# Row maxima of the attention scores: two block transposes and a maximum over SBUF replaced by two transposing maxima that read PSUM

## The chip, the cores and the metric

One core of a Trainium2 chip runs the whole program. The metric is the device time of one launch in microseconds (us), median of several runs.

## What is computed

The input x has 64 sequences of 64 tokens with 128 features. Every sequence passes first through a decoder layer (self-attention, cross-attention with a context, a feed-forward block), and then through a mixed block: two attention mixers weighted by a router, and two of eight experts chosen by a second router. Cut to what matters here:

```python
# four attentions in all: self, cross, and the M = 2 mixers; 16 heads of 8 features
scores = einsum('bhqd,bhkd->bhqk', q, k) / sqrt(8)
scores = where(mask == 0, -1e9, scores)          # the first two only
attn = softmax(scores, axis=-1)
out = einsum('bhqk,bhkd->bhqd', attn, v)
...
x = x + decoder_layer(layernorm(x), ctx)
x = x + mixed_block(layernorm(x))
```

The softmax is the place of the change: before the exponential a maximum over the keys is subtracted from the scores.

## The kernel before, in words

The 64 sequences are worked on in groups of 8 (GB = 8, 512 tokens). Two groups, called s = 0 and s = 1, are in flight, and a loop of NIT = 4 iterations goes over them. Each group has four attentions ("cores" in the code, the table CORES on line 34: group and attention number a), so an iteration has 8 of them. An attention is cut into 4 pairs of sequences: NP = 32 pairs in an iteration, 128 in the program.

The order of the work is one list, made by `schedule()` (lines 75 to 234), and every engine walks through the same list and does those units that are its own. For a pair n the units are:

- S, twice (c = 0 and c = 1, one for each sequence of the pair). TensorE writes the scores of one sequence into half of the PSUM slot psS[n % 3], 128 x 512: the partitions hold 2 x 64 keys (two head groups g), the columns 8 heads x 64 queries (line 1174; lines 1177 and 1180 add the masks of self- and cross-attention). VectorE then takes the 32 x 32 blocks of this half apart (S_, lines 914 to 925). `dve.transpose` turns each block, so that queries lie on partitions and keys in the free dimension, and writes the half into the SBUF tile `tr`. After the second half one `tensor_reduce` takes the maximum over each 32 keys of all 1024 columns of `tr` and writes `rmax`, 128 x 32.
- T. TensorE turns `rmax` into psT (line 1188); VectorE takes the maximum over the two remaining key blocks in two instructions (m2, line 942); GpSimd spreads it to `dd` (line 625).
- N. VectorE inverts the softmax sums of an earlier pair (rd, line 949) and scales its outputs (on, line 954).
- O. TensorE turns `on` into psT (line 1217), ScalarE copies it to o2 (line 722).
- H. TensorE adds minus the maxima to the scores in PSUM (line 1193), ScalarE takes the exponential into `pr` (line 711).
- W. TensorE multiplies `pr` by the values with a column of ones appended (16 matmuls of 36 columns, line 1205, the records say x16 for eight matmuls in the program since each of float32 counts twice), and writes over the front of the same PSUM slot.

`period()` (line 143) sets the order of one period, in which pair n+1 gets its scores while pair n is finished: T(n), N(n-1), a side unit, S(c=0, n+1), O(n-1), H(n), a side unit, S(c=1, n+1), a side unit, W(n), a side unit; then T(n+1) opens the next period. Side units are the projections, layer norms, feed-forward and expert matmuls, which fill the time between. So on TensorE the instruction just ahead of T(n+1) is W(n), or a side unit behind it, and T(n+1) waits for the semaphore `maxed` of pair n+1. On VectorE the side units stand between the two halves of S, and between S and T. All engines run their instructions in order.

Stages without pairs ("gaps", line 132) hold norms and experts only.

Of the kernel before, what the change touches and what calls it, by code (L numbers as in the profile page):

```python
# [7 lines left out]
AX = mybir.AxisListType  # L8
# [4 lines left out]
P = 128  # L13
B, S, D = 64, 64, 128
# [22 lines left out]
NP = NPAIR * len(CORES)  # L37
NSLOT = 3
# [213 lines left out]
def build(nc, x, ctx_in, mask_sa, mask_ca, w, out):  # L252
# [8 lines left out]
    with ExitStack() as stack:  # L261
        def sb(name, shape, dt=F32):
            return stack.enter_context(nc.sbuf_tensor(name, shape, dt))

        def sbs(name, shape, dt=F32, n=NS):

            return [sb(f"{name}_{i}", shape, dt) for i in range(n)]

        def sem(name, per_step):

            s = Signal(stack.enter_context(nc.semaphore(name)), per_step, int(per_step > 0))
            if per_step:
                primed.append(s.sem)
            return s

        def sems(name, per_step):
            return [sem(f"{name}_{i}", per_step) for i in range(NS)]
# [70 lines left out]
        kst = sbs("kst", [P, GB, 2, S])  # L348
        vb = sbs("vb", [P, GB, 2, HALF, VW], n=3)
        o2 = sbs("o2", [P, GB, S])  # L350
        tr = sb("tr", [P, 2 * 512])
        rmax = sb("rmax", [P, 2, 32])
        m2 = sb("m2", [64, 2, 32], BF16)
        dd = sb("dd", [64, 2, 512], BF16)
# [5 lines left out]
        psS = [stack.enter_context(nc.psum_tensor(f"psS{i}", [P, 1024], F32)) for i in range(NSLOT)]  # L360
# [20 lines left out]
        QD = 16 * HALF  # L381
        qd_first, qd_second = sem("qd_first", len(SPREAD)), sem("qd_second", len(SPREAD))
        qd_in = sems("qd_in", QD * len(CORES) // 2)
        scored, turned, maxed = sem("scored", 2 * NP), sem("turned", 2 * NP), sem("maxed", NP)
        max_t, max_q, max_d = sem("max_t", NP), sem("max_q", 2 * NP), sem("max_d", NP)
        shifted, exped, pved = sem("shifted", NP), sem("exped", NP), sem("pved", NP)
        inverted, normed = sem("inverted", NP), sem("normed", 2 * NP)
# [19 lines left out]
        def done(it, signal, n):  # L407

            return signal.sem, signal.at(it, max(n, 0))
# [363 lines left out]
        def _(dve):  # L773
# [140 lines left out]
            def S_(it, c, n):  # L914

                dve.wait_ge(*done(it, scored, 2 * n + c + 1))
                if c == 0:
                    dve.wait_ge(*done(it, maxed, n))
                dve.transpose(tr[:, 512 * c:512 * c + 512], psS[n % NSLOT][:, 512 * c:512 * c + 512])\  # L919
                    .then_inc(turned.sem, 1)  # L920
                if c == 1:
                    dve.wait_ge(*done(it, turned, 2 * n + 2))
                    dve.wait_ge(*done(it, max_t, n - 1))
                    dve.tensor_reduce(rmax[:, n % 2, :], tr[:, :].rearrange("p (c k) -> p c k", k=32), axis=AX.X,  # L924
                                      op=ALU.max).then_inc(maxed.sem, 1)

            def spread_(it, s, a):

# [144 lines left out]
            def late_(it, s, _):  # L1073
                dve.wait_ge(late_in.sem, N_LATE)

            mine = {"late": late_, "stats": stats_, "shift": shift, "norm": norm_, "spread": spread_, "q": q, "k": k_,
                    "S": S_, "T": T_, "N": N_, "wo": wo_, "fo": fo, "mix": mix, "mean": mean, "logits": logits,
                    "probs": probs, "select": select, "init": init, "eo": eo}
            with dve.Fori(0, NIT) as it:
# [10 lines left out]
        def _(pe):  # L1090
# [91 lines left out]
                last.then_inc(scored.sem, 1)  # L1182

            def T_(it, _, n, outputs):
                pe.wait_ge(*done(it, maxed, n + 1))
                pe.wait_ge(*done(it, o_sb, 2 * outputs))
                pe.wait_ge(*done(it, max_q, 2 * n))
                pe.transpose(psT[0:32, 256:384], rmax[:, n % 2, :], ident[:, :]).then_inc(max_t.sem, 1)  # L1188
# [89 lines left out]
            with pe.Fori(0, NIT) as it:  # L1278
                maxima = outputs = 0
                for place, (unit, s, arg, _) in enumerate(order):  # L1280
                    if unit == "S":
                        S_(it, s, arg, uses.after[place])
                    elif unit == "T":
                        T_(it, s, arg, outputs)
                        maxima = arg + 1
                    elif unit == "O":
                        O_(it, s, arg, maxima)
                        outputs = arg + 1
                    elif unit in mine:
                        mine[unit](it, s, arg)  # L1290
# [34 lines left out]
```

## Time and profile before

| what | value |
|---|---|
| runs (us) | 1507.64, 1525.15, 1537.11 |
| median (us) | 1525.15 |
| span of the profiled execution (us) | 1515.0 |
| mean granted TensorE clock | 0.886 of full |
| TensorE matmul busy | 1303.5 us, 86% |
| VectorE busy | 913.4 us, 60% |
| ScalarE, GpSimd busy | 33%, 21% |

The profiled execution leaves a span, from its first to its last instruction. No separate device time of that execution is at hand, so what lies around the span is only known as the distance from 1515.0 to the median of the runs, 10.2 us, and the three runs lie 29 us apart. In the tables of the profile PE is the matmul side of TensorE and PEld its weight loads, DVE is VectorE, ACT is ScalarE, POOL is GpSimd. In a timeline row the first number is the start in us, the second the length in us of the merged instructions, and the bracket tells how long the engine sat idle before it and what released it.

### The profile page before, as it was taken

The numbers are of one execution on the slowest core, as the hardware profiler recorded it, in microseconds if no ns is written. First come the engines' busy times: TensorE is split into PE (matmuls) and PEld (weight loads), VectorE is DVE, ScalarE is ACT, GpSimd is POOL, SyncE is SP. The second block draws the span as 40 slices with busy tenths as digits, with TensorE's granted clock in tenths as the row PEclk, the third lists the DMA queues.
The fourth block names the chain that finished last, engine by engine and source line by source line (L and its number), as shares of the span: only waits on it lengthen the run. The fifth ranks groups of instructions, "written<-read, shape, count | busy, mean of one in ns | idle before, by whom it ended". The sixth has DMA issues, their size and how long they took to land.

```text
span 1515.0 us, 20694 instructions
## 1 busy us (share of the span) xinstructions
PE 1303.5 (86%) x6063; PEld 771.2 (51%) x6063; DVE 913.4 (60%) x2528; ACT 498.9 (33%) x879; POOL 314.6 (21%) x292
## 2 busy tenths in 40 slices
PE   1889988988898897888988998898889999788898
PEld 0444455555554454554654445545555445545566
DVE  1566656775567636876566555676556654577653
ACT  0333233334342233333433223333434213333252
POOL 4123222110123213111022222211112321221100
PEclk9999798899999779898999669888999967989899
DMA  4100001000100001000000000100010000010000
GB/s 131 36 8 4 4 8 32 8 8 1 37 8 4 5 1 35 12 8 1 15 23 8 4 4 8 32 8 8 1 37 8 4 4 1 12 28 15 1 1 14
DMA packets 33896, 22.17 MB, mean 15 GB/s; under 512 B 9200, under 2 KB 29424, under 8 KB 33776
## 3 DMA queue, kind: packets, MB, share of 16 engines
q1 hardware_dynamic: 33776, 20.70, 5.3%
q8 instruction: 59, 0.97, 0.3%
q14 instruction: 61, 0.50, 0.1%
HBM read 11.51 MB, written 2.36 MB: 9 GB/s over the span
## 4 chain that ended last, share of the span: by engine, by line
PE 57%; DVE 20%; issue 14%; POOL 3%; SPq 2%; ACT 2%; DMA 1%; DVEq 0%; POOLq 0%; ACTq 0%
PE psS L1174 13%; PE psS L1205 10%; DVE rmax L924 4%; PE psS L1263 4%; PE psS L1193 4%; PE psS L1269 4%; DVE tr L919 3%; PE psT L1217 3%; PE psG L1149 2%; PE psS L1244 2%; PE psG L1226 2%; DVE on L954 2%; PE psT L1188 2%; PE psS L1180 2%; DVE rd L949 2%
## 5 line engine op out<-in xcount | busy, mean ns | idle before, releaser
L1174 PE MATMUL psS<-qd,kst 128*128 128x512 f32 x512 | 330.8, 733 | 16.4 <-DVE qd L932 6.3
L1205 PEld LDWEIGHTS psS<-vb,pr 128*128 128x128 f32 x2048 | 270.7, 210 | 51.5 <-issue 28.2
L625 POOL TENSOR_TENSOR dd<-heads_eq,m 64x512 bf16<-64x512 bf16 x128 | 132.6, 1036 | 758.6 <-DVE m L942 758.6
L919 DVE STREAM_TRANSPOSE tr<-psS 128x512 f32<-128x512 f32 x256 | 183.2, 716 | 157.4 <-PE psS L1180 71.8
L1205 PE MATMUL psS<-vb,pr 128*128 128x36 f32 x2048 | 272.5, 293 | 4.0 <-ACT pr L711 3.8
L722 ACT ACTIVATE o<-psT 64x128 f32<-64x128 f32 x256 | 68.8, 269 | 500.3 <-PE psT L1217 497.2
L924 DVE TENSOR_REDUCE rmax<-tr 128x32 f32<-128x1024 f32 x128 | 156.1, 1220 | 4.4
L711 ACT ACTIVATE pr<-psS 128x1024 f32<-128x1024 f32 x128 | 131.1, 1025 | 27.0 <-PE psS L1193 25.0
L1069 DVE SCALAR_TENSOR_TENSOR acc<-psS,wsel,acc 128x128 f32<-128x128 f32 x252 | 70.8, 344 | 103.1 <-PE psS L1269 103.0
L1269 PEld LDWEIGHTS psS<-e,eht 128*128 128x128 f32 x1008 | 120.9, 193 | 22.6 <-issue 21.0
L1174 PEld LDWEIGHTS psS<-qd,kst 128*128 128x128 f32 x512 | 90.3, 219 | 65.3 <-issue 50.7
L1269 PE MATMUL psS<-e,eht 128*128 128x128 f32 x1008 | 123.1, 276 | 0.0
L1263 PE MATMUL psS<-ft,e 128*128 128x512 f32 x226 | 115.3, 627 | 6.8 <-issue 5.5
L942 DVE TENSOR_REDUCE m<-psT 32x32 bf16<-32x64 f32 x256 | 54.5, 213 | 102.4 <-PE psT L1188 98.4
L755 ACT ACTIVATE eht<-psS 128x512 f32<-128x512 f32 x113 | 66.8, 597 | 118.0 <-PE psS L1263 117.8
L1217 PE MATMUL psT<-ident,on 128*64 128x128 f32 x256 | 58.6, 317 | 49.3 <-DVE on L954 48.1
L1193 PE MATMUL psS<-dd,spread 64*128 64x512 bf16 x256 | 93.3, 451 | 3.6 <-POOL dd L625 3.6
L1217 PEld LDWEIGHTS psT<-ident,on 128*64 128x64 f32 x256 | 20.5, 120 | 132.6 <-issue 132.6
L954 DVE TENSOR_TENSOR on<-psS,rd 64x128 f32<-64x128 f32 x256 | 74.0, 289 | 8.5
L1263 PEld LDWEIGHTS psS<-ft,e 128*128 128x128 f32 x226 | 40.9, 200 | 43.5 <-issue 43.5
L949 DVE RECIPROCAL rd<-psS 128x32 f32<-128x32 f32 x128 | 45.7, 357 | 25.3 <-PE psS L1205 21.6
L595 POOL TENSOR_TENSOR rs<-rs,mhalf_pow 128x4 f32<-128x4 f32 x32 | 32.4, 1013 | 129.9 <-DVE rs L851 129.9
(171 smaller groups left out, 1421.4 us busy)
## 6 DMA issues: line engine op xcount, KB each, us to landing
qd<-qt SPq DMA_DIRECT2D x160, 32.0 KB, 2.0
xt<-in_x SPq DMA_DIRECT2D x9, 256.0 KB, 3.1
ct<-in_ctx SPq DMA_DIRECT2D x9, 256.0 KB, 3.4
pm_int<-in_mask_Bx1x1xS_if SPq DMA_DIRECT2D x9, 256.0 KB, 3.6
out<-acc SPq DMA_DIRECT2D x9, 256.0 KB, 2.3
qd<-qt SPq DMA_DIRECT2D x96, 16.0 KB, 1.8
e<-in_L_ffn_fw SPq DMA_DIRECT2D x1, 1024.0 KB, 5.8
w<-in_L_xattn_ff_w SPq DMA_DIRECT2D x2, 256.0 KB, 5.0
```

Source lines behind the costliest of these rows:

```text
L625: pool.tensor_tensor(out=dd[:, n % 2, :].rearrange("p (c q) -> p c q", q=32), in0=heads_eq[:, :].unsqueeze(2).broadcast_to([64, 16, 32]), ...
L711: act.activation(pr[:, n % 2, :, :].rearrange("p b c -> p (b c)"), psS[n % NSLOT][:, :], ACT.Exp, scale=SCALE).then_inc(exped.sem, 1)
L919: dve.transpose(tr[:, 512 * c:512 * c + 512], psS[n % NSLOT][:, 512 * c:512 * c + 512])\
L924: dve.tensor_reduce(rmax[:, n % 2, :], tr[:, :].rearrange("p (c k) -> p c k", k=32), axis=AX.X, op=ALU.max).then_inc(maxed.sem, 1)
L949: dve.reciprocal(rd[:, n % 2, :], o[:, :, :, DK]).then_inc(inverted.sem, 1)
L954: dve.tensor_tensor(out=on[r, n % 2, :, :].rearrange("p b (c d) -> p (b c) d", d=DK), in0=o[r, :, jj, 0:DK], in1=rd[r, n % 2, :].rearrange ...
L1174: last = pe.matmul(dst, kst[k % 2][:, b, :, :].rearrange("p g k -> p (g k)"), qd[k % 2][:, :, S * b:S * b + S], start=True, stop=a > 1)
L1193: last = pe.matmul(psS[n % NSLOT][:, 512 * c:512 * c + 512], spread[:, c, :], dd[:, n % 2, :], start=False, stop=True, skip_group_check=True)
L1205: last = pe.matmul(psS[n % NSLOT][:, VB * c + 36 * t:VB * c + 36 * t + 36], pr[:, n % 2, c, P * t:P * t + P], vb[k % 3][:, 2 * i + c, :, 2 ...
L1217: last = pe.transpose(psT[0:64, P * c:P * c + P], on[:, n % 2, c, :], ident[:, :])
L1263: pe.matmul(dst, e1[:, e, c, :], ft[s][5][:, :], start=True, stop=True).then_inc(sem_, 1)
L1269: last = pe.matmul(dst[:, P * t:P * t + P], eht[:, e % 2, c, P * t:P * t + P], e2[:, e, c, :], start=c == 0, stop=c == NC - 1)
```

## The change

Per pair, VectorE's two block transposes into `tr` and the one maximum over `tr` are replaced by two maxima. Each reads its half of the scores straight from PSUM with `apply_transpose=True`: the 32 x 32 blocks are turned on the way in, and the maximum over 32 keys of each block column goes into 16 of the 32 columns of `rmax`. The semaphore `turned` is gone; `maxed` counts two per pair instead of one, and TensorE's T waits for the second. The first half no longer waits for `maxed` of the pair before (there is no `tr` to protect), but, as the second half does, for `max_t` of pair n-2, since `rmax` has two buffers. `tr` shrinks to the 256 columns that the setup uses.

```diff
-        tr = sb("tr", [P, 2 * 512])
+        tr = sb("tr", [P, 2 * D])
...
-        scored, turned, maxed = sem("scored", 2 * NP), sem("turned", 2 * NP), sem("maxed", NP)
+        scored, maxed = sem("scored", 2 * NP), sem("maxed", 2 * NP)
...
             def S_(it, c, n):
 
                 dve.wait_ge(*done(it, scored, 2 * n + c + 1))
-                if c == 0:
-                    dve.wait_ge(*done(it, maxed, n))
-                dve.transpose(tr[:, 512 * c:512 * c + 512], psS[n % NSLOT][:, 512 * c:512 * c + 512])\
-                    .then_inc(turned.sem, 1)
-                if c == 1:
-                    dve.wait_ge(*done(it, turned, 2 * n + 2))
-                    dve.wait_ge(*done(it, max_t, n - 1))
-                    dve.tensor_reduce(rmax[:, n % 2, :], tr[:, :].rearrange("p (c k) -> p c k", k=32), axis=AX.X,
-                                      op=ALU.max).then_inc(maxed.sem, 1)
+                dve.wait_ge(*done(it, max_t, n - 1))
+                dve.tensor_reduce(rmax[:, n % 2, 16 * c:16 * c + 16],
+                                  psS[n % NSLOT][:, 512 * c:512 * c + 512].rearrange("p (c k) -> p c k", k=32),
+                                  axis=AX.X, op=ALU.max, apply_transpose=True).then_inc(maxed.sem, 1)
...
             def T_(it, _, n, outputs):
-                pe.wait_ge(*done(it, maxed, n + 1))
+                pe.wait_ge(*done(it, maxed, 2 * n + 2))
```

VectorE, pair 1 of the first attention of an iteration, kernel before (names with _1 belong to group 1, xt is its input, st and mv its norm's statistics; psS1 is the PSUM slot of the pair):

```order
L919 STREAM_TRANSPOSE tr<-psS1 128x512 [waits maxed,scored]
L844 BN_STATS st_1<-xt_1 128x6 [waits x_in_1]
L844 BN_STATS st_1<-xt_1 128x6 x3
L848 BN_AGGR mv_1<-st_1 128x2 [waits stats_1]
...
L919 STREAM_TRANSPOSE tr<-psS1 128x512 [waits scored]
L924 TENSOR_REDUCE rmax<-tr 128x32 [waits max_t,turned]
```

VectorE, the same place after the change:

```order
L918 TENSOR_REDUCE rmax<-psS1 128x16 [waits max_t,scored]
L844 BN_STATS st_1<-xt_1 128x6 [waits x_in_1]
L844 BN_STATS st_1<-xt_1 128x6 x3
L848 BN_AGGR mv_1<-st_1 128x2 [waits stats_1]
...
L918 TENSOR_REDUCE rmax<-psS1 128x16 [waits max_t,scored]
```

A row stands for a row at the same place, and the third instruction of the pair is gone; no other instruction of VectorE moves. TensorE's, ScalarE's and GpSimd's lists have the same rows in the same order.

## Rows read from the trace of the kernel before

**Rows 1.** The page: busy time by engine, and the chain that ended last
```profile
PE 1303.5 (86%) x6063; PEld 771.2 (51%) x6063; DVE 913.4 (60%) x2528; ACT 498.9 (33%) x879; POOL 314.6 (21%) x292
...
PE 57%; DVE 20%; issue 14%; POOL 3%; SPq 2%; ACT 2%; DMA 1%; DVEq 0%; POOLq 0%; ACTq 0%
PE psS L1174 13%; PE psS L1205 10%; DVE rmax L924 4%; PE psS L1263 4%; PE psS L1193 4%; PE psS L1269 4%; DVE tr L919 3%; PE psT L1217 3%; PE psG L1149 2%; PE psS L1244 2%; PE psG L1226 2%; DVE on L954 2%; PE psT L1188 2%; PE psS L1180 2%; D
```
**Rows 2.** What TensorE's matmul side waited for: us in total, times, longest us
```profile
PE psT L1217 <- DVE on L954: 48.1, 67, 0.9
PE psS L1132 <- DVE hat L878: 31.4, 12, 4.3
...
PE psT L1188 <- DVE rmax L924: 22.6, 50, 1.6
```
**Rows 3.** Groups of VectorE's instructions: busy us, mean ns of one | idle before
```profile
L919 DVE STREAM_TRANSPOSE tr<-psS 128x512 f32<-128x512 f32 x256 | 183.2, 716 | 157.4 <-PE psS L1180 71.8 <-PE psS L1177 48.2 <-PE psS L1174 32.6
L924 DVE TENSOR_REDUCE rmax<-tr 128x32 f32<-128x1024 f32 x128 | 156.1, 1220 | 4.4
...
L949 DVE RECIPROCAL rd<-psS 128x32 f32<-128x32 f32 x128 | 45.7, 357 | 25.3 <-PE psS L1205 21.6
...
L989 DVE TENSOR_REDUCE nsum<-ft 128x8 f32<-128x512 f32 x16 | 10.9, 682 | 0.2
...
L867 DVE RECIPROCAL rs<-rs 128x4 f32<-128x4 f32 x24 | 4.3, 178 | 1.8 <-DVE rs L865 1.1
```
**Rows 4.** Timeline of a pair of cross-attention in which T waited
```profile
850.43 0.38 PE L1180 MATMUL psS<-ones_row,pm_bias 1*128 1x512 bf16 x1
850.74 1.86 PEld L1205 LDWEIGHTS psS<-vb,pr 128*128 128x128 f32 x16 [0.23 <-issue]
850.75 1.98 PE L1205 MATMUL psS<-vb,pr 128*128 128x36 f32 x16
850.85 0.72 DVE L919 STREAM_TRANSPOSE tr<-psS 128x512 f32<-128x512 f32 x1 [1.11 <-PE psS L1180]
851.60 1.22 DVE L924 TENSOR_REDUCE rmax<-tr 128x32 f32<-128x1024 f32 x1
...
852.88 0.28 PE L1188 MATMUL psT<-ident,rmax 128*32 128x128 f32 x1 [0.16 <-DVE rmax L924]
```
**Rows 5.** Timeline of a pair in which T did not wait
```profile
287.02 1.22 DVE L924 TENSOR_REDUCE rmax<-tr 128x32 f32<-128x1024 f32 x1
...
287.41 1.87 PE L1205 MATMUL psS<-vb,pr 128*128 128x36 f32 x16
...
289.12 0.28 PE L1188 MATMUL psT<-ident,rmax 128*32 128x128 f32 x1
```
**Rows 6.** Timeline of TensorE: first and last of the eight longest waits of T
```profile
80.96 0.28 PE L1188 MATMUL psT<-ident,rmax 128*32 128x128 f32 x1 [1.61 <-DVE rmax L924]
...
1344.19 0.29 PE L1188 MATMUL psT<-ident,rmax 128*32 128x128 f32 x1 [1.44 <-DVE rmax L924]
```
**Rows 7.** Timeline of a pair at the lower clock
```profile
859.38 3.63 PE L1205 MATMUL psS<-vb,pr 128*128 128x36 f32 x16
...
860.24 1.22 DVE L924 TENSOR_REDUCE rmax<-tr 128x32 f32<-128x1024 f32 x1
...
862.82 0.41 PE L1188 MATMUL psT<-ident,rmax 128*32 128x128 f32 x1
```
**Rows 8.** Busy us (count) by stretch, granted clock: two like pairs, then around two falls
```profile
812.80:820.30 7.50, 6.65 (x35) 3.86 (x35) 4.71 (x9) 1.56 (x3) 1.03 (x1) 1.00 0.00 0
842.90:852.90 10.00, 9.84 (x36) 4.98 (x36) 4.71 (x9) 1.57 (x3) 1.04 (x1) 0.66 0.01 2
...
249.70:259.70 10.00, 7.44 (x39) 4.14 (x38) 8.33 (x28) 2.59 (x6) 2.48 (x3) 1.00 0.02 3
259.70:269.90 10.20, 9.47 (x28) 5.21 (x29) 7.75 (x27) 1.64 (x4) 2.63 (x3) 0.50 0.00 0
...
1335.10:1345.10 10.00, 7.63 (x43) 4.62 (x42) 8.36 (x27) 3.04 (x7) 2.04 (x2) 1.00 0.03 6
1345.10:1358.70 13.60, 12.87 (x34) 6.23 (x34) 9.53 (x33) 3.13 (x6) 3.08 (x3) 0.50 0.00 0
```

## The prediction

> **What bounds the kernel now.** I read the page first. TensorE's matmul side is busy 1303.5 of 1515.0 us, 86%, VectorE 60% [rows 1]. The chain that ended last is TensorE for 57%, and VectorE for 20%, of which the maximum (line 924) is 4% and the block transpose (line 919) 3% [rows 1]. Taken alone this says that some 113 us of the time go through the two operations that the change touches (7.5%). That is not what can be won: a chain names the late one of two arrivals, and not how close the other was. So the second view is that of TensorE's own waits. T, the instruction that needs `rmax`, sat idle for the maximum 50 times, for 22.6 us together, 1.6 us at the longest [rows 2]. Two larger waits stand beside it: `on` (48.1 us, 67 times) and the norms' `hat` (31.4 us, 12 times) [rows 2]. The reader is to see that the bound is TensorE, and that VectorE matters only where T stands waiting.
>
> The third view is the timeline of single pairs. In the common case, W(n) and the second half of the scores end together and W runs for some 2 us while VectorE transposes (0.72 us) and takes the maximum (1.22 us). T starts 0.16 us after the last matmul of W, and 2.13 us after W's start (852.88 against 850.75) [rows 4]. Where the maximum was early, T starts 1.71 us after W's start (289.12 against 287.41) [rows 5]: it is drawn into the tail of W, and W itself is recorded as 1.87 us instead of 1.98. So a recorded wait of 0.16 us costs 2.13 - 1.71 = 0.42 us, that is, each wait costs 0.27 us more than its record. At the lower clock W takes 3.63 us, the maximum ends 1.36 us before T starts, and nothing is waited for [rows 7].
>
> **The change, part by part.**
>
> Removed per pair: two transposes of 716 ns and one maximum over 1024 columns of 1220 ns, 2652 ns [rows 3]. Added: two maxima over 512 columns read through the transposing front end from PSUM. The trace has no such instruction. From below: an ordinary maximum (sum) over 128x512 takes 682 ns [rows 3], and a fused one can't do with less passes. From above, nearest: if the engine turned the blocks in one pass and reduced in another, 716 + 682 = 1398 ns. Far above: an operation whose rate is not one element per cycle, such as the reciprocal, 357 ns for 32 elements and 178 ns for 4 [rows 3], 179 / 28 = 6.4 ns an element, so 178 + 508 x 6.4 = 3.4 us for 512. I take 0.72 us, the row of the transpose, which has the same source, the same shape and the same turning of blocks, and differs only in what it writes.
>
> A rule bears on this choice. The Trainium skill, Vector Engine (DVE) Microarchitecture Reference, section 3.8, has the block transposition in front of the arithmetic, "Pipelined to sustain one element per cycle per lane", and lets it be set under any operation. By it the fused maximum is one pass and costs what the transpose costs, against the two passes of my nearer upper bound; by the rule the sum below is 31.6 us, by two passes some 26. That transposing and reducing can be one is shown by no run here, only the 716 ns of the transpose alone.
>
> VectorE's busy time falls by 128 x (2652 - 1440) = 155 us. By itself this is worth nothing: VectorE is idle 40% of the time, and I cost it at zero except at T. The path is different: from the landing of the second scores to `maxed` it is now 0.72 + 0.03 + 1.22 = 1.97 us [rows 4], and will be 0.72. T's release comes 1.24 us earlier in each of the 128 pairs (1.25 less rounding). What takes the place of the wait is TensorE's own queue: T can't start before 1.71 us after W's start, and in the pair of rows 4 its release would come at about 851.6, 0.8 us before that.
>
> Sum over the waits: 50 waits of 22.6 us together [rows 2], plus 50 x 0.27 = 13.5 for the tails, 36.1 us. Eight of them are longer than what the change can give, four of 1.6 and four of 1.44 us [rows 6]: VectorE has a norm or a mask step between the halves, so that the second half is late as well. They cost 1.6 + 0.27 and 1.44 + 0.27, and give back only 1.24 each: 4 x 0.65 + 4 x 0.47 = 4.5 us less. That leaves 31.6 us, call it 32. The other 78 pairs give nothing; TensorE was busy with W or a side unit, or at the lower clock.
>
> Behind T all moves up with it. m2, rd and `on` are a chain that begins at T and keeps its length, so the 48.1 us of waits for `on` [rows 2] stay. The waits for `hat` lie mostly in the stages without pairs and stay. The first half now waits for `max_t` of pair n-2, which is more than a period old: nothing. Nothing is queued behind a new wait. `tr` costs no time.
>
> The clock. The mean granted clock is 0.886, so the lower level (1.2 GHz, 0.50 in the rows) held for 22.8% of the span, 346 us. What it costs comes from two like pairs: 7.5 us at full clock, 10.0 us with a mean of 0.66, that is with 6.8 us at the lower level [rows 8]: 2.5 / 6.8, about 0.36 us lost per us. All in all 125 us. In all four iterations the clock falls 1.4 or 0.9 us behind the 1.44 us wait of T, after 10 us in which PE was busy for 7.4 to 7.6, and stays low for 10.2 to 13.6 us [rows 8]. If the shorter wait kept the clock up there, it would be worth (2 x 10.2 + 2 x 13.6) x 0.36 = 17 us. If it only shifts where the falls come, nothing, or as much the other way: a fall stands also behind a stretch that was busy as any (the pair of 842.9). Bounds -17 and +17, I take 5 us of gain, since the closed waits make the matmuls denser.
>
> Total: 32 + 5 = 37 us. Against the profiled span that is 1515.0 to 1478; against the median of the runs, 1525.15 to 1488.
>
> **The rivals.**
>
> A, part of it comes back. The fused maximum takes two passes (1.40 us), and then T's release is only 0.56 us earlier: the waits of 0.16 us still go whole (0.42 each), the eight long ones give 0.56 in place of 1.24, less 5.4 us, together 26. Or the clock falls 15 us more often. Either way or both, a gain of some 10 to 22 us, 1509. For it: TensorE is 86% busy and its clock moved the three runs of the same kernel 29 us apart. Against it: the transposes' own rate.
>
> B, the clock comes back with it: 32 us and the 17 us of the four falls, and a few more in other pairs, 1525 - 57 = 1468. For it: the falls stand at the same place in all four iterations, right behind the longest wait of T. Against: at 842.9 and at other places the clock falls in the middle of dense work.
>
> C, slower: the transposing maximum isn't pipelined at one element per cycle. The point from which it decides is 1.97 us for one, the length of the present way. At 3.4 us, the reciprocal's rate, `maxed` comes 1.45 us later in each pair: 50 x 1.45 = 72 us where T already waits, and in the other 78 pairs the slack of 0.9 us (rows 5: 288.24 to 289.12) to 1.4 us [rows 7] leaves some 0.3 us, 23 us. Together 95 us, 1620; VectorE would be at 913 - 339 + 870 = 1444 us, near the bound itself. For it: no row of this trace shows the instruction. Against it: both its halves, transpose and reduce, run at one element per cycle here.
>
> D, nothing comes of it: T is early and the wait turns up at another instruction of TensorE, H or O. Time 1522. Against it: GpSimd's `dd` and VectorE's `on` both begin at T. This has little.
>
> **How the numbers follow.** The forecast (its own range 1476 to 1502) 0.50; A 0.27; B 0.13; D 0.04; C 0.03, and 0.03 for a clock that comes out worse by over 35 us. About 2% (1494.6) is what a measurement of this kernel tells from no change. Of the forecast 0.42 lies below that, all of B and a small part of A (0.03): 0.58 faster. Slower by over 2% is C and half of the last, and the far side of A's clock: 0.05. The rest, 0.37, is within 2%. The range runs from B's side to no change: 1458 to 1525.
>
> **What would show it.** The profile after should have two maxima of about 0.72 us per pair from PSUM and no transposes, VectorE near 758 us. The wait of T for `rmax` should be a few us in eight places, T should follow W's start by 1.71 us at full clock, and the wait for `on` should be as it was, near 48 us. VectorE's share of the chain falls to some 13%. The step on the clock is right if the mean granted clock is 0.89 to 0.90 and the falls behind the second long wait are gone. A maximum of over 1.2 us, a new wait at O or H, or a mean clock below 0.87 would make the prediction wrong.

## The result and the profile after

The changed kernel takes 1420.35 us (median of 4 runs, 1397.76 to 1426.83) against 1530.12 us before (the three runs shown above and a fourth of 1535.08): a ratio of 0.926, with a 95% interval of 0.913 to 0.939. The ratio is taken from the faster executions of each kernel, so it is not exactly 1420.35 / 1530.12. That is a gain of 110 us, three times the 37 us that were forecast, and outside the stated range of 1458 to 1525. The profiled execution has a span of 1425.1 us and a time of 1426.83, so 1.7 us lie around the span. The spans fell by 90 us, 1515.0 to 1425.1, and this is what the traces can explain. The medians lie 110 us apart and the profiled spans 90, since single executions of one kernel differ by 29 us (1507.64 to 1537.11 before, 1397.76 to 1426.83 after).

The page after, busy time, the chain, and the new instruction's group, against [rows 1, 3]:

```profile
PE 1226.4 (86%) x6063; PEld 747.0 (52%) x6063; DVE 755.9 (53%) x2400; ACT 498.5 (35%) x879; POOL 318.8 (22%) x292
...
PE 62%; issue 15%; DVE 13%; POOL 4%; ACT 2%; SPq 2%; DMA 1%; DVEq 0%; POOLq 0%; ACTq 0%
...
L918 DVE TRANSPOSE_TENSOR_REDUCE rmax<-psS 128x16 f32<-128x512 f32 x256 | 183.3, 716 | 115.7 <-PE psS L1172 38.6
```

The new instruction takes 716 ns, to the nanosecond what the transpose took, and VectorE is down from 913.4 to 755.9 us, 157 us less (155 were forecast). Its share of the chain is 13%, as forecast. But TensorE lost 77 us of busy time with the same 6063 matmuls. A wait that goes away doesn't make a matmul shorter: this is the first sign that something else moved.

What TensorE's matmul side waited for, after the change, against [rows 2]:

```profile
PE psT L1212 <- DVE on L949: 53.5, 84, 0.8
...
PE psT L1183 <- DVE rmax L918: 4.4, 8, 0.6
```

T's waits fell from 22.6 us in 50 places to 4.4 in 8. Other waits grew by part of that: the one for `on` from 48.1 us in 67 places to 53.5 in 84, and that of H for GpSimd's `dd`, before and after:

```profile
PE psS L1193 <- POOL dd L625: 3.6, 5, 0.8
PE psS L1188 <- POOL dd L625: 6.2, 8, 0.9
```

A pair after the change, against [rows 4]:

```profile
828.89 0.39 PE L1175 MATMUL psS<-ones_row,pm_bias 1*128 1x512 bf16 x1
...
829.21 1.98 PE L1200 MATMUL psS<-vb,pr 128*128 128x36 f32 x16
829.32 0.72 DVE L918 TRANSPOSE_TENSOR_REDUCE rmax<-psS 128x16 f32<-128x512 f32 x1 [2.57 <-PE psS L1175]
...
831.02 0.28 PE L1183 MATMUL psT<-ident,rmax 128*32 128x128 f32 x1
```

`rmax` is ready 0.83 us behind W's start, and T starts 1.81 us behind it (1.70 in the pair before, 824.05 against 822.35), with no wait. 1.81 is the common distance after the change in self- and cross-attention, where it was 2.13 before. What the whole period gained shows in two T's that follow each other at full clock, before and then after:

```profile
812.80 0.28 PE L1188 MATMUL psT<-ident,rmax 128*32 128x128 f32 x1 [0.16 <-DVE rmax L924]
820.35 0.29 PE L1188 MATMUL psT<-ident,rmax 128*32 128x128 f32 x1 [0.16 <-DVE rmax L924]
```
```profile
774.15 0.28 PE L1183 MATMUL psT<-ident,rmax 128*32 128x128 f32 x1
781.27 0.28 PE L1183 MATMUL psT<-ident,rmax 128*32 128x128 f32 x1
```

The period is 7.12 us in place of 7.55, 0.43 us less.

The rest is in the clock. Its mean rose from 0.886 to 0.927: 346 us at the lower level became 210. Busy time by stretch tells where. The columns are the stretch and its length, busy us and count of PE, PEld, DVE, ACT and POOL, then the granted clock (1.00 is 2.4 GHz, 0.50 is 1.2), the DMA's share and GB/s. First the kernel before, the masked half (T of pair 0 to T of pair 15: self- and cross-attention) in iterations 1, 2 and 4, then the mixers (pairs 16 to 31) in iterations 1 and 4:

```profile
64.00:191.30 127.30, 116.02 (x512) 61.93 (x512) 83.31 (x190) 37.75 (x71) 34.90 (x29) 0.88 0.02 5
418.80:550.00 131.20, 120.44 (x512) 63.36 (x512) 83.32 (x190) 37.75 (x71) 34.90 (x29) 0.84 0.02 5
...
1139.90:1277.20 137.30, 128.11 (x512) 67.25 (x512) 83.31 (x190) 37.71 (x71) 34.88 (x29) 0.79 0.02 4
244.30:355.00 110.70, 93.59 (x457) 55.88 (x458) 84.12 (x228) 37.76 (x71) 19.56 (x19) 0.92 0.04 8
...
1330.20:1446.70 116.50, 101.40 (x458) 58.53 (x458) 84.11 (x228) 37.74 (x71) 19.57 (x19) 0.85 0.03 8
```

After the change, masked half in iterations 1 and 2, mixers in iteration 2:

```profile
65.10:177.10 112.00, 101.68 (x512) 56.37 (x511) 63.65 (x175) 37.89 (x71) 35.87 (x29) 0.98 0.02 6
404.50:515.00 110.50, 100.11 (x513) 55.72 (x511) 63.71 (x175) 37.89 (x71) 36.26 (x29) 1.00 0.02 6
...
567.40:680.90 113.50, 101.27 (x458) 60.00 (x457) 66.15 (x213) 38.02 (x71) 19.57 (x19) 0.83 0.03 8
```

The masked half is at full clock in three iterations of four, where before it spent 31 to 58 us of each at half. The mixers went the other way. Time at the lower clock is twice the length times one minus the clock (with more digits of the clock than the rows show). Summed over the four iterations: masked 178 us before and 3 after, mixers 113 before and 150 after.

### The profile page after: what moved, and what is told of

It reads as the page before. It is cut to its first block, busy times and chain, and to the rows that moved or that the text cites. A ratio compares the mean times of both kernels' runs of the same rounds, so it can differ in the third digit from the quotient of the medians.

```text
span 1425.1 us, 20685 instructions
## 1 busy us (share of the span) xinstructions
PE 1226.4 (86%) x6063; PEld 747.0 (52%) x6063; DVE 755.9 (53%) x2400; ACT 498.5 (35%) x879; POOL 318.8 (22%) x292
## 4 chain that ended last, share of the span: by engine, by line
PE 62%; issue 15%; DVE 13%; POOL 4%; ACT 2%; SPq 2%; DMA 1%; DVEq 0%; POOLq 0%; ACTq 0%
PE psS L1200 15%; PE psS L1169 11%; PE psS L1264 5%; PE psS L1258 5%; PE psS L1188 4%; PE psT L1212 3%; PE psG L1221 2%; PE psG L1144 2%; PE psS L1239 2%; DVE on L949 2%; DVE rd L944 2%; PE psG L1258 2%; DVE hat L878 2%; DVE m L937 2%; SPq L488 1%
## 5 line engine op out<-in xcount | busy, mean ns | idle before, releaser
L1169 PE MATMUL psS<-qd,kst 128*128 128x512 f32 x512 | 299.4, 669 | 9.8 <-ACT kst L693 6.0
L1200 PEld LDWEIGHTS psS<-vb,pr 128*128 128x128 f32 x2048 | 263.5, 205 | 53.0 <-issue 26.6
L1200 PE MATMUL psS<-vb,pr 128*128 128x36 f32 x2048 | 263.4, 288 | 4.0 <-ACT pr L711 4.0
L918 DVE TRANSPOSE_TENSOR_REDUCE rmax<-psS 128x16 f32<-128x512 f32 x256 | 183.3, 716 | 115.7 <-PE psS L1172 38.6
L1169 PEld LDWEIGHTS psS<-qd,kst 128*128 128x128 f32 x512 | 84.6, 206 | 53.7 <-issue 42.1
L1212 PE MATMUL psT<-ident,on 128*64 128x128 f32 x256 | 53.6, 294 | 53.7 <-DVE on L949 53.5
L1188 PE MATMUL psS<-dd,spread 64*128 64x512 bf16 x256 | 85.4, 417 | 6.2 <-POOL dd L625 6.2
L705 ACT ACTIVATE vb<-psG 64x256 f32<-64x256 f32 x128 | 48.5, 379 | 26.2 <-PE psG L1144 23.6
```

Of the source, the lines that this page charges most:

```text
L918: dve.tensor_reduce(rmax[:, n % 2, 16 * c:16 * c + 16], psS[n % NSLOT][:, 512 * c:512 * c + 512].rearrange("p (c k) -> p c k", k=32), axis ...
L1169: last = pe.matmul(dst, kst[k % 2][:, b, :, :].rearrange("p g k -> p (g k)"), qd[k % 2][:, :, S * b:S * b + S], start=True, stop=a > 1)
L1188: last = pe.matmul(psS[n % NSLOT][:, 512 * c:512 * c + 512], spread[:, c, :], dd[:, n % 2, :], start=False, stop=True, skip_group_check=True)
L1200: last = pe.matmul(psS[n % NSLOT][:, VB * c + 36 * t:VB * c + 36 * t + 36], pr[:, n % 2, c, P * t:P * t + P], vb[k % 3][:, 2 * i + c, :, 2 ...
L1212: last = pe.transpose(psT[0:64, P * c:P * c + P], on[:, n % 2, c, :], ident[:, :])
```

## The experiments

The theory formed on these traces is W: the direct gain is T's waits, as forecast, and the rest is the clock, which in the masked half hangs on T's waits. (These letters name theories, not the units W and T of the program or the rivals of the prediction.) The rivals were VectorE's load (V), and falls of the clock placed by chance or by the length of what goes before (L, P). Later runs divide W: either what TensorE does ahead of T counts (A), or only how late T comes (T). In the table, low is time at the lower clock in the four masked and the four mixer stretches of the profiled run, and T is how far behind W's start T starts in the common masked pair. The ratio is to the kernel before on the same chip (its medians there are 1519.6 to 1529.5 us), with its 95% interval. The columns of low clock come from one execution each. Between the four executions of the changed kernel alone the low clock of the whole program differs by 71 us (clock 0.927 to 0.951), so differences of some tens of us between two rows prove nothing by themselves.

| kernel | T us | low, masked | low, mixers | median us | ratio |
|---|---|---|---|---|---|
| before | 2.13 | 178 | 113 | 1530.1 | 1 |
| after | 1.7 to 1.8 | 3 | 150 | 1420.4 | 0.926 (0.913 to 0.939) |
| second_twice | no wait | 0 | 106 | 1424.7 | 0.935 (0.928 to 0.942) |
| first_twice | no wait | 3 | 126 | 1424.5 | 0.936 (0.928 to 0.943) |
| second_between | 1.94 | 82 | 72 | 1455.1 | 0.957 (0.950 to 0.963) |
| second_thrice | 2.07 | 150 | 41 | 1478.6 | 0.971 (0.964 to 0.978) |
| by_halves | mostly no wait | 14 | 154 | 1456.3 | 0.951 (0.942 to 0.960) |
| masked_only | as after | 14 | 143 | 1445.9 | 0.946 (0.941 to 0.951) |
| mixers_only | 2.19 | 181 | 65 | 1488.6 | 0.973 (0.967 to 0.979) |
| before_filled | 2.13, with matmuls | 106 | 109 | 1506.8 | 0.984 (0.978 to 0.990) |
| after_filled | 2.04, with matmuls | 20 | 55 | 1418.9 | 0.927 (0.922 to 0.933) |
| after_shift | as after | 20 | 140 | 1425.7 | 0.933 (0.925 to 0.942) |
| before_shift | as before | 188 | 95 | 1543.4 | 1.013 (1.006 to 1.020) |
| fill_before_o | as after | 0 | 14 | 1384.3 | 0.911 (0.905 to 0.917) |
| fill_o_three | as after | 0 | 55 | 1395.4 | 0.911 (0.904 to 0.918) |
| before_fill_o | as before | 96 | 24 | 1465.4 | 0.957 (0.949 to 0.966) |

**VectorE's load or T's release.** second_twice, first_twice and by_halves change the one without the other; second_thrice changes both.

```diff
 # second_twice: if c == 1, first_twice: if c == 0, second_thrice: two times if c == 1
+                for _ in range(1 if c == 1 else 0):
+                    dve.tensor_reduce(again[:, :], psS[n % NSLOT][...], axis=AX.X, op=ALU.max, apply_transpose=True)
                 dve.tensor_reduce(rmax[:, n % 2, 16 * c:16 * c + 16], ...
```

> The changed kernel, with the second half's transposing maximum taken twice (the first time into a scratch tile), so that T's release comes 1.43 us behind the scores in place of 0.72, and VectorE is busy 92 us longer. Theory W (the gain is in T's waits, and through them in the clock): T starts at the earliest 1.71 us behind the start of W, so 1.43 is still early enough in the common pair, and only the eight longest waits come back, some 6 us: 1420 to 1435, mean clock as after the change (0.93). Rival V (VectorE's load is what counts): half of the load that the change took off is back, so half of the gain goes, 1475. Rival L (the clock falls where chance puts it): any time between 1400 and 1500, with no order among the kernels of this series.

> The changed kernel, with the first half's transposing maximum taken twice: the same 92 us more on VectorE, but not on the way from the second scores to T. Theory W: T's waits stay gone, 1420 to 1430, clock 0.93. Rival V: 1475, as second_twice. Rival L: no order.

> The changed kernel, with the second half's maximum taken three times: T's release 2.17 us behind the scores, 0.2 us later than before the change; VectorE 184 us busier than after it, at about 940 us. Theory W: T waits again in 50 or more pairs, 32 us come back and 12 more, and the clock goes down to where it was before the change, 0.88 to 0.89: 1530 to 1550. Rival V: 1530 as well. Rival L: no order; if the clock has nothing to do with the waits it stays near 0.93 and the time is 1465.

```diff
 # by_halves, on the kernel before: each half is reduced behind its own transpose
-                if c == 1:
...
-                    dve.tensor_reduce(rmax[:, n % 2, :], tr[:, :].rearrange("p (c k) -> p c k", k=32), axis=AX.X,
-                                      op=ALU.max).then_inc(maxed.sem, 1)
+                dve.tensor_reduce(rmax[:, n % 2, 16 * c:16 * c + 16],
+                                  tr[:, 512 * c:512 * c + 512].rearrange("p (c k) -> p c k", k=32), axis=AX.X,
+                                  op=ALU.max).then_inc(maxed.sem, 1)
```

> The kernel before, with its maximum taken in two halves, each behind its own transpose: per pair two transposes of 716 ns and two maxima of 682 ns, 2.80 us in place of 2.65 us, so VectorE is 18 us busier than before, but T's release comes 1.44 us behind the second scores in place of 1.97. Theory W: nearly the whole gain without the new instruction, 1420 to 1440, clock 0.93. Rival V: no gain, 1530 or more. Rival L: no order.

With VectorE 73 to 75 us busier than after the change (830.5 and 828.6 us; the extra instruction adds 0.57 to 0.58 us and not 0.72, since with no semaphore between them they overlap) both `_twice` kernels keep nearly the whole gain, and V falls. by_halves has VectorE at 927.7 us, more than before the change, and gains 72 us without the new instruction. It misses its 1420 to 1440 by some 16 us: four of the eight long waits of T got longer and not shorter, 1.82 us instead of 1.44,

```profile
244.97 0.28 PE L1187 MATMUL psT<-ident,rmax 128*32 128x128 f32 x1 [1.82 <-DVE rmax L922]
```

since there the norm's steps between the halves now stand behind another 0.69 us; and the masked half, 114 us, is 3 us longer than in second_twice. So load has a price where the second half is late already; these few waits are far from the whole 16 us.

second_thrice missed too: 1479 where 1530 to 1550 was expected. Its three maxima overlap, so that T comes 2.07 us behind W's start, and not later than before. The timeline of a common pair, and two masked stretches and one of the mixers:

```profile
464.39 1.98 PE L1205 MATMUL psS<-vb,pr 128*128 128x36 f32 x16
464.50 1.31 DVE L920 TRANSPOSE_TENSOR_REDUCE again<-psS 128x16 f32<-128x512 f32 x2 [0.39 <-PE psS L1177]
465.73 0.68 DVE L923 TRANSPOSE_TENSOR_REDUCE rmax<-psS 128x16 f32<-128x512 f32 x1
...
466.46 0.28 PE L1188 MATMUL psT<-ident,rmax 128*32 128x128 f32 x1
```
```profile
64.90:199.00 134.10, 126.90 (x512) 65.38 (x512) 81.49 (x205) 37.87 (x71) 36.26 (x29) 0.80 0.02 5
422.20:550.90 128.70, 120.28 (x512) 63.19 (x511) 81.43 (x205) 37.90 (x71) 35.86 (x29) 0.84 0.02 5
...
252.10:359.90 107.80, 90.65 (x457) 54.03 (x458) 83.71 (x243) 37.88 (x71) 19.58 (x19) 0.95 0.04 8
```

The masked half has most of its low clock back, 150 us. The mixers have the least of the series so far, 41 us, although T waits there as well; that, more than the masked half, is why the time stayed below 1500 (in the profiled runs the mixers' stretches are 26 us shorter than before the change, the masked ones 17).

**A third dose.** second_between puts T's start between the two.

```diff
+                for j, w_ in enumerate((512, 384) if c == 1 else ()):
+                    dve.tensor_reduce(again[:, j, 0:w_ // 32], psS[n % NSLOT][:, 512 * c:512 * c + w_]..., apply_transpose=True)
```

> The changed kernel with two extra transposing maxima, of 512 and 384 columns, ahead of the second half's own, so that T's release comes about 1.78 us behind the scores: with second_thrice, 1.91 us there, T waited 0.09 us in the common masked pair and started 2.07 us behind W's start; here it should start at about 1.94, between 1.71 (no wait) and 2.07. A third dose of the same cause. Theory W: the lower clock in the masked half lies between none (no wait) and 150 us (second_thrice), the time 1440 to 1465. Rival P: the masked half's lower clock doesn't follow the dose: none, or more than 150 us.

```profile
440.02 1.97 PE L1205 MATMUL psS<-vb,pr 128*128 128x36 f32 x16
441.96 0.28 PE L1188 MATMUL psT<-ident,rmax 128*32 128x128 f32 x1
```

T starts 1.94 us behind W, and the masked half has 82 us of low clock. In order of T's start, 1.71 to 1.81, 1.94, 2.07 and 2.13 us, the masked half spends 3, 82, 150 and 178 us at the lower clock. The dose orders it, and chance (L) has no order to offer. VectorE's load rises along this series too (755.9, 889.7, 905.7, 913.4 us), but by_halves, at 927.7 us and 14 us of low clock, rules it out as the cause. The last step, 150 to 178, is too small to count by itself.

**Half by half.** The new instruction in one half of the pairs, the old code in the other (`if n < 16:` and `if n >= 16:` around the two versions of S_).

> The transposing maxima in self- and cross-attention alone (pairs 0 to 15 of an iteration), the transposes and the maximum over SBUF in the mixers. In the traces so far the lower clock in the masked half of the pairs fell from 177 us before the change to 3 after it, and in the mixers it rose from 113 to 150. Theory W (the clock of the masked half hangs on T's waits there): 18 us of waits and 174 x 0.36 = 63 us of clock come from this half, so 1445 or, if the mixers lose nothing on the clock, some 10 us less; the masked half without low clock. Rival P (the clock's falls move with the length of everything that goes before, whatever that is): the masked half has falls again, 1480.

> The reverse: transposing maxima in the mixers alone (pairs 16 to 31). Theory W: the masked half keeps its 150 to 180 us of lower clock, and the gain is the 14 us of waits in the mixers, less or more what the clock does there: 1500 to 1525. Rival P: the masked half's lower clock changes by more than 60 us although nothing in it was changed.

masked_only, masked half and mixers of iteration 1, then mixers_only, the same:

```profile
65.70:176.20 110.50, 100.18 (x513) 55.76 (x511) 63.63 (x175) 37.88 (x71) 35.84 (x29) 1.00 0.02 6
...
229.40:340.70 111.30, 94.19 (x458) 55.50 (x458) 83.98 (x228) 37.84 (x71) 19.54 (x19) 0.92 0.04 8
```
```profile
64.60:194.70 130.10, 117.75 (x511) 63.30 (x512) 84.97 (x190) 37.56 (x71) 33.84 (x29) 0.87 0.02 5
...
247.00:348.50 101.50, 85.18 (x459) 51.04 (x457) 65.85 (x213) 38.01 (x72) 19.56 (x19) 1.00 0.04 9
```

The masked half's clock answers to its own waits (14 against 181 us), and 80 of the gain come with the masked half and 37 with the mixers, 117 for 110 together. The mixers of mixers_only ran at full clock in two iterations, in 101.5 us. The expected 1500 to 1525 was too slow, by an estimate mostly for that reason: 65 us of low clock there in place of 113 are worth 16 us. The mixers' clock does not answer to their own waits in the same way: with their code as before the change, those of masked_only have 143 us.

**Is it the emptiness of the wait, or only the time?** before_filled and after_filled place work into T's wait.

```diff
             def T_(it, _, n, outputs):
+                for _ in range(4):
+                    pe.matmul(psT[:, 384:512], fill_w[:, :], fill_w[:, :], start=True, stop=True, ...)
```

> The kernel before, with four small bf16 matmuls (128 x 128, into unused columns of psT, 0.2 us together) ahead of each T: TensorE works where it waited, and no wait is shortened. Where T waits they cost nothing, in the other 70 pairs 0.2 us each, 14 us. Theory A (what TensorE does ahead of T decides the clock, and the wait hurts since nothing runs in it): the lower clock in the masked half falls by half or more, 90 us x 0.36 = 32 us, 1510. Rival T (it is T's lateness that matters, by the time that passes without scores, and the filler changes nothing): clock 0.886, 1540.

> The changed kernel with the same four small matmuls ahead of T: 128 x 0.2 = 26 us more work for TensorE. Theory A: the 150 us of lower clock in the mixers fall by half, and the time comes out where it was, 1420. Rival T: clock as after or a little lower, 1445.

In the kernel before, the masked low clock falls from 178 to 106 us, which is less than the half that A asked for, and the kernel gets 1.6% faster with more work in it (0.978 to 0.990). In the changed kernel 26 us of work cost nothing, since the low clock falls by some 80 us (95 less in the mixers, 17 more in the masked half). The stronger sign is T's place. A common masked pair of after_filled:

```profile
444.40 1.98 PE L1204 MATMUL psS<-vb,pr 128*128 128x36 f32 x16
446.21 0.39 PE L1182 MATMUL psT<-fill_w 128*128 128x128 bf16 x4
446.44 0.27 PE L1187 MATMUL psT<-ident,rmax 128*32 128x128 f32 x1
```

T starts 2.04 us behind W with matmuls in between, and the masked half has 20 us of low clock; in second_thrice it starts at 2.07 with nothing in between, and has 150. So it is what TensorE does ahead of T that counts, and not T's lateness: A held.

**Is it the place?** 1.8 us of matmuls once per iteration, in the stage without pairs, shift all that follows.

```diff
             def fo(it, s, _):
+                for _ in range(32 if s else 0): pe.matmul(psT[:, 384:512], fill_w[:, :], fill_w[:, :], ...)
```

> The changed kernel with 32 small bf16 matmuls (1.8 us) once in each iteration, in the stage without pairs in the middle: all that follows is late by 1.8 us, 7 us in the whole, and the iteration's length is another. Theory W: the masked half stays free of the lower clock wherever it comes to lie, at most one short fall in an iteration; the mixers' 38 us in an iteration may change, since nothing in their own work holds them. 1415 to 1440. Rival P: the masked half gets falls of 20 us and more in an iteration.

> The same 1.8 us in the kernel before. Theory W: the masked half keeps 25 to 60 us of the lower clock in each iteration, 1520 to 1545. Rival P: the masked half's falls go away or halve in some iteration.

The masked half keeps its state in both (20 and 188 us): P falls for it. before_shift took 20 us more than the kernel before (1.006 to 1.020), of which the added matmuls are 7; the rest stays unexplained. The mixers of after_shift had 41, 38, 21 and 41 us in the four iterations, where the unshifted kernel had the same 37.5 in each. Their falls do move with the place.

**A kernel that beats both.** TensorE waits for `on` ahead of each O in any case, 53.5 us in 84 pairs. The filler goes there, into the half of the PSUM slot that the next scores will overwrite.

```diff
             def O_(it, _, n, maxima):
+                for _ in range(8 if pairs[0] == maxima + 1 else 0):
+                    pe.matmul(psS[maxima % NSLOT][:, 512:640], fill_w[:, :], fill_w[:, :], start=True, stop=True, ...)
```

> The changed kernel with eight small bf16 matmuls (0.45 us at full clock) ahead of each O, where TensorE waits for `on` in any case: 53.5 us in 84 pairs, 0.6 us each. In these they cost nothing, in the other pairs up to 0.45 us each, 20 us. Theory A (what TensorE does in the thin stretches decides the clock): the lower clock goes from 210 us to 130 us or less, worth 27 us or more, so 1395 to 1415, and a kernel faster than the changed one. Rival: as filler ahead of T, given back in work, 1420 to 1430.

The condition holds for 112 of the 128 O's (896 more matmuls in the records). The page, a masked stretch and one of the mixers, and the timeline around a filler:

```profile
PE 1213.7 (88%) x6959; PEld 765.7 (55%) x6959; DVE 755.1 (55%) x2400; ACT 497.7 (36%) x879; POOL 319.0 (23%) x293
```
```profile
391.90:503.30 111.40, 106.77 (x625) 61.96 (x623) 63.73 (x175) 37.78 (x71) 36.24 (x29) 1.00 0.02 6
...
555.60:658.20 102.60, 92.77 (x570) 58.98 (x569) 65.89 (x213) 37.97 (x71) 19.56 (x19) 0.98 0.04 9
```
```profile
575.29 1.10 PE L1170 MATMUL psS<-qd,kst 128*128 128x512 f32 x2
576.23 0.61 PE L1209 MATMUL psS<-fill_w 128*128 128x128 bf16 x8
577.05 0.38 PE L1216 MATMUL psT<-ident,on 128*64 128x128 f32 x2 [0.21 <-DVE on L950]
```

1384.28 us (1383.5 to 1392.2), 36 us below the changed kernel and below the 1395 to 1415 that were expected. The ratios' intervals overlap slightly (0.905 to 0.917 and 0.913 to 0.939, from different chips), but all four executions lie below all four of the changed kernel (1392.2 at the most against 1397.8 at the least), and after_shift on the same chip has 0.925 to 0.942. The filler stands in the wait, of which 0.21 us is still left behind it. The masked stretch is 0.9 us longer than in the changed kernel, and the mixers' is 11 us shorter. The fillers compute nothing that is used.

> The changed kernel with three small matmuls ahead of each O instead of eight. Theory A (the clock is decided by how much TensorE does in the thin stretches): a clock between 0.93 (none) and 0.975 (eight), 1390 to 1415. Rival (any matmul there is enough): clock 0.975 and, since less is added, 1375 to 1384.

With three instead of eight the mixers' low clock is 55 us, between 150 and 14, and the time 1395: A again, by dose.

**With the same filler in the kernel before.**

> The kernel before with the eight small matmuls ahead of each O that took the changed kernel to 1384 us at a clock of 0.97. If the change's gain is some 37 us of T's waits and the rest clock, then with the clock at 0.96 to 0.98 here too the distance to 1384 is what the waits give: 1384 + 37 = 1421, give or take 12. If the clock here stays at 0.93, 15 to 20 us more. Rival (the 51 us are not the clock's): the clock rises to 0.96 and the time stays above 1460.

This missed: 1465 us, and the clock only 0.940; at a clock of 0.93 some 1453 us at the most had been allowed. The mixers are nearly clean (24 us), but the masked half keeps 96 us of low clock with its waits of T in place. That it fell from 178 at all, with T still 2.13 us behind W, shows that matmuls at another place of the period help as well, and not only those just ahead of T. The worst masked stretch, and the mixers of iteration 1:

```profile
1106.20:1238.50 132.30, 125.07 (x624) 70.52 (x624) 83.33 (x190) 37.56 (x71) 34.86 (x29) 0.86 0.02 5
242.40:349.50 107.10, 94.69 (x569) 60.15 (x570) 83.99 (x228) 37.73 (x71) 19.56 (x19) 0.98 0.04 8
```

So the clock was not held equal, and the distance in span to fill_before_o, 1465.8 - 1381.9 = 84 us, has to be split by the price below: 177 - 62 = 115 us less low clock are 42 us, which leaves 42 for the waits, against 36 found otherwise. The split holds within some 6 us, but not by the clean test that was meant.

## Why the prediction was wrong

The mechanism of the waits was right in the main. The instruction costs 716 ns (0.72 taken, 1.40 and 3.4 were the bounds), and T's waits fell as named, to eight places. Three of its details were off. T follows W at 1.81 us in the common masked pair and not at 1.71, though the period still gained 0.43 us against the 0.42 taken. The eight long waits gave back less than 1.24 us each: in the first iteration the one of 1.61 us is 0.45 us after the change, and the one of 1.44 us is 0.60. And waits for `on` and `dd` grew by 5.4 and 2.6 us, where they were to stay as they were. The sum was nearly right even so. In the masked stretches of the kernel before, length and low clock lie near one line (the third stretch 1.6 us below it), 127.3 us with 31 at the lower level and 137.3 with 58: 0.37 us lost per us, so 116.1 us at full clock, against 110.5 after. That is 5.6 us an iteration. The mixers give 0.34 us per us, 104.9 us at full clock before and 101.5 after (the full-clock length in mixers_only), 3.4 an iteration. Together 4 x 9.0 = 36 us where 32 were forecast. It is an estimate, since both lines are drawn well past their points. The Trainium skill, Vector Engine (DVE) Microarchitecture Reference, section 3.8, puts the block transposition in front of the arithmetic, at one element per cycle per lane. The prediction took from it that turning and reducing are one pass; the 716 ns measured here agree, and the two-pass bound of 1398 ns falls.

What failed is the step on the clock, "Bounds -17 and +17, I take 5 us of gain". It measured 174 x 0.37 = 64 us of gain in the masked half and 37 x 0.34 = 13 us of loss in the mixers, 51 in all. 36 + 51 = 87 of the 90 us between the spans; the price per us of low clock, 0.36, had been right. The sign that was named for this step, a mean clock of 0.89 to 0.90, failed with it: it was 0.927. The changed kernel's own runs show the price again: 1426.8 us at a clock of 0.927 and 1397.8 at 0.951 are 71 us less at the lower level for 29 us, 0.41.

The bound went wrong in its range, and in two ways. It counted only the four falls behind the long waits, in the mixers, and these did not vanish: after the change the clock still falls some 15 us into the mixers (from 245.20, below).

```profile
229.50:245.00 15.50, 11.68 (x60) 6.58 (x58) 11.17 (x44) 5.56 (x11) 5.06 (x5) 0.99 0.08 19
245.20:255.30 10.10, 10.10 (x30) 5.15 (x29) 6.56 (x25) 2.11 (x6) 2.05 (x2) 0.51 0.00 0
```

And it passed over the masked half, whose waits are mostly 0.16 us each by the record, because the clock there fell "in the middle of dense work". The recorded busy share did not show where the clock was at risk. W is recorded as busy for 1.98 us, with 16 matmuls of 36 columns; then comes T, of one tile. The wait lengthens just this stretch, in about half of the masked pairs. (That W's own matmuls are too little work is argued; no run changed them.) Busy time by stretch in the kernel before, around the pairs of T at 842.90 and 852.88:

```profile
843.40:850.00 6.60, 6.60 (x17) 2.61 (x15) 2.59 (x7) 1.57 (x3) 1.04 (x1) 0.50 0.00 0
850.20:853.50 3.30, 3.13 (x20) 2.34 (x20) 2.21 (x4) 0.00 (x0) 0.00 (x0) 1.00 0.02 5
853.60:870.50 16.90, 16.90 (x42) 7.02 (x41) 8.62 (x28) 3.91 (x7) 5.63 (x5) 0.50 0.00 0
```

Both falls stand less than 1 us behind the start of a T that had waited 0.16 us [rows 4 for the second], and through all 16.9 us at the lower clock the engine is recorded as busy. They are no exception: of the 16 falls in the four masked stretches, 13 begin within 1.4 us of the start of a T that had waited. That the masked half's falls come from what is missing ahead of T was shown by the doses and the fillers; how the chip weighs the work there was not.

The Trainium skill, TensorE: Matmul & The Clock Gate, section "A second HAM failure mode: psum-queue depth-cycling", says that frequent short idles between groups of matmuls can make the clock swing. The second_between and second_thrice runs agree: 0.13 and 0.26 us more before T than the 1.81 us of the changed kernel brought 82 and 150 us of low clock, though at 1.94 us the trace records no idle time at T at all. Read beside the 346 us at the lower level, it should have put the whole 125 us of clock loss into the bounds.

Rival B of the prediction named this mechanism, put it on the wrong falls and priced it at some 20 us. C and D fell. Against its rival A, the instruction takes one pass and the clock gave more and not less.

What stays open: why the mixers' low clock went up with the change (113 to 150 us) and was lowest, without a filler, where T waits (41 us in second_thrice). after_shift shows that it depends on the place in time; which property of the place it is was not tried. The half-by-half runs narrow it: with the masked half changed the mixers had 143 and 150 us, whichever code was their own, and with the masked half as before 113 and 65. So the rise may come with the masked half; but second_twice, with a clean masked half too, had 106, and each figure is one execution. And 16 us of by_halves are only partly accounted for.

## What to carry to other kernels

Where the mean granted clock is below full, work out the time at the lower level and its price from stretches of the same work, and put all of it into the bounds of any change that closes or opens short waits of TensorE: here the 32 waits of the masked half, 10.9 us by the record and mostly 0.16 us each, decided over 64 us more. A stretch that is recorded as busy is not thereby safe. Where TensorE must wait anyway, small matmuls in the wait can pay: 36 us here.

## What was not expected of the hardware

- The transposing maximum costs what the bare block transpose costs: 716 ns for 128 x 512 in float32 from PSUM, while an ordinary maximum over 128 x 512 in SBUF took 686 ns in by_halves.
- Transposing maxima with no semaphore between them overlap: the second costs 0.57 to 0.58 us of busy time instead of 0.72, and three take 1.91 us.
- 512 and more useless matmuls made a kernel faster: 4 ahead of each T by 1.6%, 8 ahead of 112 of the 128 O's by 4.3% (0.949 to 0.966), both in the kernel before.
- After the change three of the iterations ran alike to 0.1 us (masked stretches of 110.5, 110.5 and 110.6 us) with the same time at the lower clock in each, 37.5 us in the mixers.
